# The first mixture of experts: routed blocks of 256 rows instead of 512, one shared block moved ahead of them, and the routing arithmetic moved to earlier steps

## The chip, the cores and the metric

The kernel runs on one core of a Trainium2 chip. The metric is the device time of one execution in microseconds (us); three executions of the kernel before gave 2391.97 to 2394.04, with a median of 2392.15.

## What is computed

The program is a two-layer decoder on a stream `x` of 2048 tokens (16 tiles of 128) of 256 columns. The change touches one of its six parts, the first mixture of experts, here in the reference's own words:

```python
def _L0_ffn_ref(x, gate_w, gate_b, sw1, sb1, sw2, sb2, rw1, rb1, rw2, rb2):
    B, S, D, F, O = (4, 512, 256, 1024, 256)
    E, NS, K = (4, 2, 2)
    weights = jax.nn.softmax(x @ gate_w + gate_b, axis=-1)
    topk_w, topk_i = jax.lax.top_k(weights, K)
    sh = jax.nn.relu(jnp.einsum('bsd,ndf->bsnf', x, sw1) + sb1)
    shared = (jnp.einsum('bsnf,nfo->bsno', sh, sw2) + sb2).sum(axis=2) / NS
    rh = jax.nn.relu(jnp.einsum('bsd,edf->bsef', x, rw1) + rb1)
    eo = jnp.einsum('bsef,efo->bseo', rh, rw2) + rb2
    gathered = jnp.take_along_axis(eo, topk_i[..., None], axis=2)
    routed = (gathered * topk_w[..., None]).sum(axis=2)
    return shared + routed
...
x = x + _L0_ffn_ref(_layernorm(x, axis=-1), ...)
```

Every token goes through two shared experts and through the two best of four routed ones.

## The kernel before

`mixture` (L1223) works in **blocks**: 512 rows (token vectors) times one expert. A block has FT = 8 **steps**, numbered `m` over the whole stage and `f` within a block (0 to 7). In step `m` TensorE makes the up product of 128 hidden columns (6 matmuls with 512 columns into one of three PSUM tiles `e_u`), and then the down product of step `m - 3` (12 matmuls with 256 columns into `e_a`). Each product is three matmuls in single precision, by the high and low halves of both operands (`product`, L84). Between the two, ScalarE takes `e_u` through bias and ReLU into `e_hid` (L1523) and copies the high half of the step before into `e_hid_hi` (L1529); VectorE subtracts to make `e_hid_lo` (L1713). The transposed rows (`e_xnt`) and the weights (`e_w`) are split in the same way.

Before, there are 19 blocks: 4 of the first shared expert (one for each group of 512 tokens), then NR = 11 routed ones, then 4 of the second shared expert. NR is fixed by the worst case, (4096 + 4*511) // 512: each token is routed twice, and each expert's rows are padded to whole blocks. The rows' places are known only at run time:

- `scores`, `probabilities`, `ranks`, `choices` (VectorE, steps 11, 13, 14, 15), `count` (TensorE, step 18) and `places` (VectorE, step 19) work out each token's two rows and each block's expert (`e_row`, `e_owner`).
- GpSimd then scatters the 16 tiles twice into `sorted_in`, with 32 indirect DMAs (L1378). When all have landed, SyncE reads the first block back (`load_rows`, L1338). The read of block i+1 is issued in turn i of SyncE's loop, behind that turn's loads of weights.
- `turn` (L1410) on TensorE transposes a block's rows in steps `f` = 1 and 3 of the block before it; a second transposition waits until VectorE has split the first (`x_low`), since both use the PSUM tile `e_r`.
- A routed block has its own weights: SyncE loads two halves of 1 MB (`load_half`, L1324) and their biases into one buffer `e_raw`, each half when the half of the set before has been split. ScalarE (L1502) and VectorE (L1576) split two parts of each half, one part in each of the steps `f` = 4 to 7. The first up product of the next block waits for the first two parts (`w_split`), its first down product for all four.
- `take` adds the second bias to the output of a block (L1647) and ScalarE's queue stores it to `sorted_out`; for shared blocks it adds into `x` (L1655).
- At the end GpSimd gathers each token's two result rows with 32 indirect DMAs (L1389) after the last store, and `mix` adds them to `x`, a group at a time; groups 2 and 3 are gathered once groups 0 and 1 are mixed.

Each engine's order of work is written out as one loop over `m`; the position of a line in that loop is its position in the engine's queue. In the loop of VectorE, before:

```python
                    if m < STEPS:
                        dve.wait_ge(s["hid_high"], m + 1)
                        nc.vector.tensor_tensor(hid_lo[:, m % RING, :], hid[:, m % HID, :],
                                                hid_hi[:, m % RING, :].bitcast(F32), ALU.subtract).then_inc(s["hid_low"], 1)
                    if n + 1 < NB:
                        if GROUPS <= n + 1 and f in (2, 4):
                            low(n + 1, f // 2 - 1)
```

Semaphores carry everything between engines. The second mixture is a function of its own (`routed_experts`) and isn't touched.

## Time and profile before

| | us |
|---|---|
| median of 3 executions | 2392.15 (2391.97 to 2394.04) |
| the profiled execution | 2393.12 |
| its span in the trace | 2390.9 |
| first mixture, from its first VectorE instruction to the next part's | 862.0 to 1394.2 |
| its up and down products on TensorE | 152 steps |

The trace's times count from the start of the span. The share of TensorE in the whole span is 76%, of VectorE 62%, of ScalarE 50%. Matmuls overlap: the busy time of one (0.40 us with 512 columns) is longer than the distance to the next start, so lengths of work are read from starts, not from busy times. A wait is put down to the instruction that released it.

### The profile page before, as it was taken

Reading aid. Unit: us, or ns where it says so; the run is one execution under the profiler, and the core shown is the slowest. Engines: PE = TensorE matmul, PEld = TensorE weight load, DVE = VectorE, ACT = ScalarE, POOL = GpSimd, SP = SyncE. Lnnn points to the kernel's source line nnn. Section 1 sums busy time; section 2 is a strip of 40 time slices with the busy share of each in tenths; the row PEclk is TensorE's granted clock in tenths of the full one; section 3 lists DMA queues with packets and bytes.
Section 4 is the critical chain, followed back from the end, with each engine's and each line's share of the span. In section 5 each row is a group of like instructions: output and inputs, shape, how many; then the busy total and the mean of one; then the engine's idle time right before and its main releaser. Section 6 shows DMA issues by size and latency. Waiting matters only on the chain. (4 is left out here: it accounts for less than half of the span.)

```text
span 2390.9 us, 32914 instructions
## 1 busy us (share of the span) xinstructions
PE 1828.1 (76%) x12002; PEld 1637.4 (68%) x12002; DVE 1489.0 (62%) x2099; ACT 1186.7 (50%) x2035; POOL 801.3 (34%) x428
## 2 busy tenths in 40 slices
PE   4566657555699979399999969977989439999980
PEld 2445555455699969388888858867889328888880
DVE  4989989899666654145544546657667515454545
ACT  4576757666355544255555423324444225565540
POOL 2988887978100011400000424433333250000005
PEclk8687878777899989699999979998999669999995
DMA  6001000000100011243331240000000133334313
GB/s 214 36 27 36 27 33 30 27 35 18 36 10 9 5 42 43 86 142 123 130 129 71 65 167 1 0 20 27 10 9 0 60 120 133 134 127 148 119 64 105
DMA packets 81982, 156.56 MB, mean 65 GB/s; under 512 B 14352, under 2 KB 61200, under 8 KB 74576
## 3 DMA queue, kind: packets, MB, share of 16 engines
q1 hardware_dynamic: 61856, 124.55, 15.2%
q0 software_dynamic: 6144, 16.79, 2.2%
q10 hardware_dynamic: 13872, 13.76, 1.6%
q8 instruction: 68, 1.11, 0.2%
q14 instruction: 42, 0.34, 0.0%
HBM read 115.10 MB, written 39.98 MB: 65 GB/s over the span
## 5 line engine op out<-in xcount | busy, mean ns | idle before, releaser
L88 PE MATMUL e_a<-e_w_hi,e_hid_lo 128*128 128x256 f32 x1088 | 308.0, 283 | 0.0
L89 PE MATMUL e_a<-e_w_hi,e_hid_hi 128*128 128x256 f32 x1088 | 307.9, 283 | 0.0
L87 PE MATMUL e_a<-e_w_lo,e_hid_hi 128*128 128x256 f32 x1088 | 307.0, 282 | 0.0
L1713 DVE TENSOR_TENSOR e_hid_lo<-e_hid,e_hid_hi 128x512 fp32r<-128x512 f32 x152 | 105.0, 692 | 276.2 <-ACT e_hid_hi L1529 276.1
L384 PE MATMUL m_ps_t<-ident,m_h 128*128 128x128 f32 x512 | 103.0, 367 | 219.4 <-DVE m_h L686 189.3
L384 PEld LDWEIGHTS m_ps_t<-ident,m_h 128*128 128x128 f32 x512 | 81.9, 189 | 232.7 <-DVE m_h L686 201.4
L1523 ACT ACTIVATE e_hid<-e_u,e_b 128x512 f32<-128x512 f32 x152 | 104.9, 690 | 263.8 <-PE e_u L89 263.8
L671 DVE RECIPROCAL m_quot<-m_quot 128x512 f32<-128x512 f32 x64 | 212.8, 3331 | 27.5 <-POOL m_quot L266 27.3
L87 PE MATMUL e_u<-e_xnt_lo,e_w_hi 128*128 128x512 f32 x544 | 222.8, 410 | 5.9 <-DVE e_xnt_lo L1581 4.4
L88 PE MATMUL e_u<-e_xnt_hi,e_w_lo 128*128 128x512 f32 x544 | 216.6, 398 | 0.0
L87 PEld LDWEIGHTS e_a<-e_w_lo,e_hid_hi 128*128 128x128 f32 x1088 | 208.0, 191 | 11.1
L88 PEld LDWEIGHTS e_a<-e_w_hi,e_hid_lo 128*128 128x128 f32 x1088 | 208.0, 191 | 10.4
L89 PE MATMUL e_u<-e_xnt_hi,e_w_hi 128*128 128x512 f32 x544 | 214.6, 395 | 0.0
L89 PEld LDWEIGHTS e_a<-e_w_hi,e_hid_hi 128*128 128x128 f32 x1088 | 207.9, 191 | 0.0
L2226 DVE TENSOR_TENSOR e_hid_lo<-e_hid,e_hid_hi 128x512 fp32r<-128x512 f32 x120 | 83.0, 692 | 187.9 <-ACT e_hid_hi L2103 187.9
L395 PEld LDWEIGHTS m_ps_y<-ident,m_ht 128*128 128x128 f32 x1024 | 157.2, 240 | 8.3 <-issue 8.3
L2097 ACT ACTIVATE e_hid<-e_u,e_b 128x512 f32<-128x512 f32 x120 | 82.5, 690 | 159.8 <-PE e_u L89 148.6
L1930 POOL DMA_INDIRECT e_raw<-sorted_out,e_row x32 | 31.1, 973 | 389.3 <-DMA sorted_out<-e_block_out 380.1
L395 PE MATMUL m_ps_y<-ident,m_ht 128*128 128x128 f32 x1024 | 158.9, 322 | 0.0
L560 ACT ACTIVATE m_ps_e<-m_delta,m_half_rate 128x512 f32<-128x512 f32 x128 | 83.3, 683 | 149.5 <-DVE m_h L686 149.5
L686 DVE TENSOR_TENSOR_SCAN m_h<-m_decay,m_ps_e 128x1024 f32<-128x1024 f32 x64 | 146.3, 2286 | 2.2
L1389 POOL DMA_INDIRECT e_raw<-sorted_out,e_row x32 | 32.3, 1011 | 342.2 <-DMA sorted_out<-e_block_out 322.7
(380 smaller groups left out, 4958.2 us busy)
## 6 DMA issues: line engine op xcount, KB each, us to landing
e_raw<-in_e_W SPq DMA_DIRECT2D x56, 1024.0 KB, 4.8
m_b_all<-m_rows SPq DMA_DIRECT2D x32, 512.0 KB, 3.5
sorted_in<-zeros SPq DMA_DIRECT2D x2, 7680.0 KB, 27.1
e_block_in<-sorted_in SPq DMA_DIRECT2D x26, 512.0 KB, 6.3
sorted_out<-e_block_out ACTq DMA_DIRECT2D x26, 512.0 KB, 3.0
x_context<-in_context SPq DMA_DIRECT2D x16, 256.0 KB, 2.7
e_b<-in_e_b SPq DMA_DIRECT2D x29, 128.0 KB, 5.5
x_stream<-in_x SPq DMA_DIRECT2D x4, 512.0 KB, 5.3
```

The lines of the kernel that those rows point to most:

```text
L87: nc.tensor.matmul(out, lh, rl, start=first, stop=False, skip_group_check=skip)
L88: nc.tensor.matmul(out, ll, rh, start=False, stop=False, skip_group_check=skip)
L89: return nc.tensor.matmul(out, lh, rh, start=False, stop=last, skip_group_check=skip)
L384: last = nc.tensor.transpose(ps_t[:, b // 2, left:left + P], h[:, at, k, c, b * P:(b + 1) * P], ident[:])
L395: last = nc.tensor.matmul(ps_y[:, c, b * P:(b + 1) * P], ht[:, j % 2, b, c * P:(c + 1) * P], ident[:], start=(n == 0 and b == 0), stop=(n ...
L560: last = nc.scalar.activation(ps_e[:, c, :], delta[:, g % 2, c, :], ACT.Tanh, scale=half_rate[:, c, n:n + 1])
L671: nc.vector.reciprocal(quot[:, at, c, :], quot[:, at, c, :]).then_inc(s["half_inverted"], 1)
L686: nc.vector.tensor_tensor_scan(h[:, at, k].rearrange("p c t -> p (c t)"), a, e, 0.0, ALU.mult, ALU.add).then_inc(s["state_ready"], 1)
L1523: nc.scalar.activation(hid[:, m % HID, :], ps_u[m % UP][:], ACT.Relu, bias=b_1[:, weight_set(n) % 4, f:f + 1]).then_inc(s["hid_ready"], 1)
L1713: nc.vector.tensor_tensor(hid_lo[:, m % RING, :], hid[:, m % HID, :], hid_hi[:, m % RING, :].bitcast(F32), ALU.subtract).then_inc(s["hid_l ...
L2097: nc.scalar.activation(hid[:, i % HID, :], ps_u[i % UP][:], ACT.Relu, bias=b_1[:, j, f:f + 1]).then_inc(s["hid_ready"], 1)
L2226: nc.vector.tensor_tensor(hid_lo[:, i % RING, :], hid[:, i % HID, :], hid_hi[:, i % RING, :].bitcast(F32), ALU.subtract).then_inc(s["hid_l ...
```

## The change

- Routed blocks have 256 rows (`BT = 2 * P`): NR = (4096 + 4*255) // 256 = 19. All their tiles, products and copies are half as wide (`tiles_of`); their weights are as large as before, and there are 19 sets of them instead of 11.
- The second shared expert's block for group 0 runs as block 4, ahead of the routed ones. It uses the transposed rows that block 0 left, so nothing is transposed for it. The last three blocks are groups 1 to 3. In all 27 blocks: 8 whole and 19 half.
- Steps of the routing chain: `scores` 10, `probabilities` and `ranks` 11, `choices` 12, `count` and `places` 14; the additions of the shared biases move from steps 5 to 8 to steps 33 to 36.
- The copy and the split of transposed rows (`high`, `low`) stand ahead of the hidden tiles of the same step instead of behind them.
- SyncE loads the weights of set 1 (second shared expert) at the start, without the routing table.
- `mix` of group g at steps 204 + 4g and 205 + 4g, followed by that group's statistics.

```diff
-    BT = core.block_rows
+    BT = 2 * P
-    NB = GROUPS + NR + GROUPS
+    NB = GROUPS + 1 + NR + GROUPS - 1
+    ROUTED = GROUPS + 1
-    SCORES, COUNTS, PLACES = 11, 18, 19
-    MIX = FT * (GROUPS + NR) + FIRST_OUT + 2
+    SCORES, COUNTS = 10, 14
+    MIX = FT * (ROUTED + NR) + FIRST_OUT + 1
...
+        def tiles_of(n):
+
+            return BT // P if is_routed(n) else GB
+        def group_of(n):
+
+            return n if n < GROUPS else 0 if n == GROUPS else n - NR - GROUPS
+        def turned_in(n):
+
+            return n + 1 < NB and n + 1 > GROUPS
...
+                load_set(1, slice(1, 2))
                 sp.wait_ge(s["table_ready"], 1)
                 for i in range(NR):
                     e = sp.value_load(owner[0:1, i:i + 1], min_val=0, max_val=E - 1)
-                    load_set(i + 1, bass.ds(e + shared, 1))
+                    load_set(i + 2, bass.ds(e + shared, 1))
...
-                    if GROUPS <= n + 1 < NB and f in (1, 3):
+                    if turned_in(n) and f in (1, 3):
                         turn(n + 1, f // 2)
...
+                    if turned_in(n) and f in (2, 4):
+                        high(n + 1, f // 2 - 1)
                     if m < STEPS:
                         ac.wait_ge(s["up_ready"], m + 1)
...
+                    if m == SCORES:
+                        scores()
+                    if turned_in(n) and f in (2, 4):
+                        low(n + 1, f // 2 - 1)
                     if m < STEPS:
                         dve.wait_ge(s["hid_high"], m + 1)
...
+                    if m == SCORES + 1:
+                        probabilities()
+                        ranks()
                     if m == SCORES + 2:
-                        probabilities()
-                    if m == SCORES + 3:
-                        ranks()
-                    if m == SCORES + 4:
                         choices()
-                    if m == PLACES:
+                    if m == COUNTS:
                         places()
```

VectorE around steps 2 to 5 of a routed block. Before: the subtraction for the transposed rows (`e_xnt_lo`) comes behind the hidden tile of its own step, and between two block boundaries there are eight hidden tiles of 512 columns.

```order
L1713 TENSOR_TENSOR e_hid_lo<-e_hid,e_hid_hi 128x512 x3
L1581 TENSOR_TENSOR e_xnt_lo<-e_r,e_xnt_hi 128x512
L1713 TENSOR_TENSOR e_hid_lo<-e_hid,e_hid_hi 128x512
L1647 TENSOR_TENSOR e_block_out<-e_a,e_b 128x512 x2
L1713 TENSOR_TENSOR e_hid_lo<-e_hid,e_hid_hi 128x512
L1581 TENSOR_TENSOR e_xnt_lo<-e_r,e_xnt_hi 128x512
L1576 TENSOR_TENSOR e_w_lo<-e_raw,e_w_hi 128x1024
L1713 TENSOR_TENSOR e_hid_lo<-e_hid,e_hid_hi 128x512
L1576 TENSOR_TENSOR e_w_lo<-e_raw,e_w_hi 128x1024
```

The same place of the change:

```order
L1738 TENSOR_TENSOR e_hid_lo<-e_hid,e_hid_hi 128x256 x2
L1602 TENSOR_TENSOR e_xnt_lo<-e_r,e_xnt_hi 128x256
L1738 TENSOR_TENSOR e_hid_lo<-e_hid,e_hid_hi 128x256 x2
L1669 TENSOR_TENSOR e_block_out<-e_a,e_b 128x512
L1602 TENSOR_TENSOR e_xnt_lo<-e_r,e_xnt_hi 128x256
L1738 TENSOR_TENSOR e_hid_lo<-e_hid,e_hid_hi 128x256
L1596 TENSOR_TENSOR e_w_lo<-e_raw,e_w_hi 128x1024
L1738 TENSOR_TENSOR e_hid_lo<-e_hid,e_hid_hi 128x256
L1596 TENSOR_TENSOR e_w_lo<-e_raw,e_w_hi 128x1024
```

The first split of rows now stands behind two hidden tiles instead of three, and all tiles of rows are half as wide; the splits of the weights (`e_w_lo`) keep their width of 1024.

ScalarE in steps 4 to 6 of a routed block of the change, where the parts of the next block's weights are copied:

```order
L1524 ACTIVATE e_xnt_hi<-e_r 128x256
L1547 ACTIVATE e_hid<-e_u,e_b 128x256
L1554 ACTIVATE e_hid_hi<-e_hid 128x256
L1519 ACTIVATE e_w_hi<-e_raw 128x1024
L1547 ACTIVATE e_hid<-e_u,e_b 128x256
L1554 ACTIVATE e_hid_hi<-e_hid 128x256
L1519 ACTIVATE e_w_hi<-e_raw 128x1024
```

The copy of the rows is ahead of the hidden tile of its step; before, it stood behind `e_hid_hi` (and was 512 wide, as the two hidden tiles were).

## Rows read from the trace of the kernel before

**Rows 1.** The waits view of TensorE, first mixture: us in total, times, longest.
```profile
PE e_r L1410 <- DMA e_block_in<-sorted_in: 35.8, 1, 35.8
...
PE e_r L1410 <- DVE e_xnt_lo L1581: 21.0, 16, 1.6
```

**Rows 2.** The timeline of TensorE: start us, us busy, line, operation, idle before.
```profile
931.17 0.40 PE L87 MATMUL e_u<-e_xnt_lo,e_w_hi 128*128 128x512 f32 x1
...
932.56 0.28 PE L87 MATMUL e_a<-e_w_lo,e_hid_hi 128*128 128x256 f32 x1
...
933.99 0.40 PE L87 MATMUL e_u<-e_xnt_lo,e_w_hi 128*128 128x512 f32 x1
...
956.98 0.28 PE L89 MATMUL e_a<-e_w_hi,e_hid_hi 128*128 128x256 f32 x1
993.01 1.11 PE L1410 MATMUL e_r<-ident,e_block_in 128*128 128x128 f32 x4 [35.76 <-DMA e_block_in<-sorted_in]
```

**Rows 3.** Windows: length, each engine's busy us (count), TensorE clock, DMA share, GB/s.
```profile
959.00:961.00 2.00, 0.00 (x0) 0.00 (x0) 0.00 (x0) 0.00 (x0) 1.70 (x2) 1.00 0.37 135
961.00:963.00 2.00, 0.00 (x0) 0.00 (x0) 0.00 (x0) 0.00 (x0) 1.39 (x3) 0.55 0.19 68
...
996.00:999.00 3.00, 3.00 (x15) 2.84 (x14) 0.69 (x1) 1.69 (x3) 0.00 (x0) 0.54 0.00 0
...
1100.00:1200.00 100.00, 94.84 (x613) 85.92 (x612) 49.92 (x64) 58.00 (x89) 0.00 (x0) 1.00 0.39 135
```

**Rows 4.** The timeline of VectorE, routing chain and the step after it.
```profile
931.20 0.20 DVE L1608 TENSOR_SCALAR e_chosen<-e_rank 128x64 bf16<-128x64 f32 x1
...
946.12 0.18 DVE L1634 CAST e_row<-e_row_f 128x32 uint32<-128x32 f32 x1
...
957.11 0.69 DVE L1713 TENSOR_TENSOR e_hid_lo<-e_hid,e_hid_hi 128x512 fp32r<-128x512 f32 x1 [2.13 <-ACT e_hid_hi L1529]
```

**Rows 5.** The timeline of GpSimd and the DMA queue of SyncE, scatter and first reads.
```profile
947.24 1.23 POOL L1378 DMA_INDIRECT sorted_in<-e_y,e_row  x1 [71.14 <-DVE e_row L1634]
...
989.18 0.94 SPq L1338 DMA_DIRECT2D e_block_in<-sorted_in  x2
```

**Rows 6.** The timeline of ScalarE in step 4 of a routed block.
```profile
1055.05 0.69 ACT L1523 ACTIVATE e_hid<-e_u,e_b 128x512 f32<-128x512 f32 x1 [3.52 <-PE e_u L89]
1055.64 0.62 ACT L1529 ACTIVATE e_hid_hi<-e_hid 128x512 fp32r<-128x512 f32 x1
1056.16 0.59 ACT L1506 ACTIVATE e_xnt_hi<-e_r 128x512 fp32r<-128x512 f32 x1
1056.64 1.06 ACT L1502 ACTIVATE e_w_hi<-e_raw 128x1024 fp32r<-128x1024 f32 x1
```

**Rows 7.** VectorE's last split of a set, and the read of rows behind it.
```profile
1018.36 1.22 DVE L1576 TENSOR_TENSOR e_w_lo<-e_raw,e_w_hi 128x1024 fp32r<-128x1024 f32 x1
...
1020.51 0.42 SPq L1338 DMA_DIRECT2D e_block_in<-sorted_in  x1
```

**Rows 8.** Groups by form, whole execution: the nearest operations with 256 columns.
```profile
L1050 ACT ACTIVATE x_q_all<-x_f,x_b_scaled 128x256 f32<-128x256 f32 x32 | 13.4, 470 | 25.6 <-PE x_f L89 25.6
...
L1201 DVE TENSOR_TENSOR x_mixed_lo<-x_p,x_mixed_hi 128x256 fp32r<-128x256 f32 x32 | 13.4, 418 | 7.8 <-ACT x_mixed_hi L1082 7.8
```

**Rows 9.** DMA issues from 1100 to 1200 us: count, KB each, median us to landing.
```profile
e_raw<-in_e_W SPq DMA_DIRECT2D x8, 1024.0 KB, 4.7
...
e_block_in<-sorted_in SPq DMA_DIRECT2D x4, 512.0 KB, 6.6
e_b<-in_e_b SPq DMA_DIRECT2D x4, 128.0 KB, 5.5
```

**Rows 10.** Timelines of ScalarE's queue, GpSimd and VectorE at the stage's end.
```profile
1307.23 0.38 ACTq L1558 DMA_DIRECT2D sorted_out<-e_block_out  x1
...
1310.41 0.99 POOL L1389 DMA_INDIRECT e_raw<-sorted_out,e_row  x1 [322.70 <-DMA sorted_out<-e_block_out]
...
1390.72 1.29 DVE L1655 SCALAR_TENSOR_TENSOR x_stream<-e_a,x_stream 128x512 f32<-128x512 f32 x2 [3.21 <-PE e_a L89]
```

More of the change, by code:

```diff
@@ L1246, in is_routed, with turns_to @@
     def is_routed(n):
-        return GROUPS <= n < GROUPS + NR
+        return ROUTED <= n < ROUTED + NR
+    def tiles_of(n):
+        return BT // P if is_routed(n) else GB
+    def group_of(n):
+        return n if n < GROUPS else 0 if n == GROUPS else n - NR - GROUPS
+    def turns_to(n, k):
+        return KT * (n if n < GROUPS else n - 1) + k
     with ExitStack() as ctx:
@@ L1342, in _ @@
                 load_half(0, slice(0, 1), 1)
-                for t, a in ((before, w[f"{name}_before"]), (upper, w["e1_upper"]), (levels, w["e1_levels"][:, 0:E, :]),
-                             (numbers, w["e1_numbers"][:, 0:NR, 0:E])):
+                for t, a in ((before, w[f"{name}_before"]), (upper, w["e1_upper"]), (levels, w["e0_levels"]),
+                             (numbers, w["e0_numbers"])):
                     sp.dma_start(t[:], a).then_inc(s["small_loaded"], 16)
                 sp.dma_start(b_r[:], w[f"{name}_br"].partition_broadcast(P)).then_inc(s["small_loaded"], 16)
-                sp.dma_start(b_2[:, 3, :], w[f"{name}_b2"][1:2].squeeze(0).partition_broadcast(P)
-                             ).then_inc(s["small_loaded"], 16)
+                load_set(1, slice(1, 2))
                 sp.wait_ge(s["table_ready"], 1)
@@ L1405, in turn @@
                     if b >= GROUPS:
-                        pe.wait_ge(s["x_low"], KT * b + k)
+                        pe.wait_ge(s["x_low"], turns_to(b, k))
                     elif KT * b + k >= 5:
                         pe.wait_ge(s["x_low"], KT * b + k - 2)
-                    for t in range(GB):
+                    for t in range(tiles_of(b)):
                         last = nc.tensor.transpose(bank(b, k)[:, t * P:(t + 1) * P], source[:, t, k * P:(k + 1) * P], ident[:])
@@ L1450, in _ @@
                         for k in range(KT):
-                            last = product(nc, ps_u[m % UP][:], [a[:, k, f * P:(f + 1) * P] for a in w_1[weight_set(n) % 2]],
-                                           [a[:, k, :] for a in xnt[n % XR]], k == 0, k == KT - 1)
+                            last = product(nc, ps_u[m % UP][:, 0:tiles_of(n) * P], [a[:, k, f * P:(f + 1) * P] for a in w_1[weight_set(n) % 2]],
+                                           [a[:, k, 0:tiles_of(n) * P] for a in xnt[n % XR]], k == 0, k == KT - 1)
                         last.then_inc(s["up_ready"], 1)
@@ L1463, in _ @@
                         pe.wait_ge(s["hid_low"], d + 1)
-                        for t in range(GB):
+                        for t in range(tiles_of(n2)):
                             acc = ps_a[n2 % 2][t // 2][:, (t % 2) * DM:(t % 2 + 1) * DM]
@@ L1518, in _ @@
                     n, f = divmod(m, FT)
+                    if m == SCORES + 2:
+                        ac.wait_ge(s["excess_ready"], 1)
+                        nc.scalar.activation(excess[:], excess[:], ACT.Exp).then_inc(s["exp_ready"], 1)
+                    if turned_in(n) and f in (2, 4):
+                        high(n + 1, f // 2 - 1)
                     if m < STEPS:
@@ L1546, in _ @@
                         copy_logits(3)
-                    if m == SCORES + 1:
-                        ac.wait_ge(s["excess_ready"], 1)
-                        nc.scalar.activation(excess[:], excess[:], ACT.Exp).then_inc(s["exp_ready"], 1)
-                    if GROUPS <= n + 1 < NB and f in (2, 4):
-                        high(n + 1, f // 2 - 1)
                     if changes(n) and f >= 4:
@@ L1642, in take @@
                     if is_routed(n):
-                        i = n - GROUPS
+                        i = n - ROUTED
                         if i >= 2:
                             dve.wait_ge(s[f"out_stored_{i % 2}"], 16 * (i // 2))
-                        for h in range(2):
+                        for h in range(BT // P // 2):
                             last = nc.vector.tensor_tensor(
@@ L1651, in take @@
                     else:
-                        g = n % (GROUPS + NR)
+                        g = group_of(n)
                         for h in range(2):
@@ L1661, in shared_bias @@
                     xg = x[:, GB * g:GB * g + GB, :]
-                    link(nc.vector.scalar_tensor_tensor(out=xg, in0=b_2[:, 2, :].unsqueeze(1).to_broadcast([P, GB, DM]),
+                    link(nc.vector.scalar_tensor_tensor(out=xg, in0=b_sum[:].unsqueeze(1).to_broadcast([P, GB, DM]),
                                                         scalar=1.0 / shared, in1=xg, op0=ALU.mult, op1=ALU.add))
@@ L1734, in _ @@
                         take(r)
-                        if GROUPS + NR <= r:
+                        if not is_routed(r):
                             dve.wait_ge(s["acc_taken"], r + 1)
-                            if r > GROUPS + NR:
-                                statistics(r - GROUPS - NR)
+                        if r == NB - 1:
+                            statistics(GROUPS - 1)
                     for g in range(GROUPS):
                         for c in range(TOP):
-                            if m == MIX + 3 * g + c:
+                            if m == MIX + 4 * g + c:
                                 mix(g, c)
-                                if c == TOP - 1 and g == 0:
+                                if c == TOP - 1 and g + 1 < GROUPS:
                                     statistics(g)
@@ L2658, in constants @@
     at["e1_numbers"] = np.broadcast_to(np.arange(blocks, dtype=np.float32)[:, None], (P, blocks, 8))
+    at["e0_levels"] = np.broadcast_to(np.arange(TILES * SEQ // 256, dtype=np.float32) * 256, (P, 4, TILES * SEQ // 256))
+    blocks = (2 * TILES * SEQ + 4 * 255) // 256
+    at["e0_numbers"] = np.broadcast_to(np.arange(blocks, dtype=np.float32)[:, None], (P, blocks, 4))
     for name, n in (("e0", 4), ("e1", 8)):
```

65 lines of the change are left out of this document (34 added, 31 removed).

## The prediction

> **What bounds the stage now.** I read the waits first, then the windows, then the timelines of single engines. The reader should see three things. First, TensorE stands still once for 35.8 us: it wants to transpose the first routed rows at the end of step 25 and they arrive at 993.01 [rows 1, 2]. Second, a wait of up to 1.6 us comes back with the second transposition of every block, 21.0 us over 16 times [rows 1]. Third, between these waits TensorE is the bound: from 1100 to 1200 us it is busy for 94.8 us, VectorE for 49.9, ScalarE for 58.0, and the DMA engines have a share of 0.39 [rows 3]. So a cheaper row on TensorE counts in full, until another engine or the weights' way becomes the bound.
>
> **A ledger of the stage, before.** An up product takes 931.17 to 932.56 = 1.39 us, a down product 932.56 to 933.99 = 1.43, a step 2.82 [rows 2]. At 957.25 (956.98 plus most of that matmul) up products 0 to 25 and down products 0 to 22 are done. Left are 126 x 1.39 + 129 x 1.43 = 359.6 us. VectorE takes the last output at 1390.72 [rows 10], 433.4 us after 957.25. The gap is 35.8; after it the clock is at its lower level (1.2 of 2.4 GHz) until about 998.8 [rows 3], which costs half of 5.8 = 2.9. The rest, 35.1 us, goes to the transpositions of 15 blocks: 2.34 each, of which 1.3 are the wait [rows 1] and 1.05 are work.
>
> **1. Fewer rows.** From the same point 38 up and 41 down products are whole, 152 of each are half. A half up product is 6 matmuls of 256 columns; a down product today is 12 of them in 1.43, so 0.715 for either half. Sum: 52.8 + 58.6 + 217.4 = 328.8, against 359.6: **-30.8 us**. Bounds: half of a whole up product (0.695) would give 3 more; 0.75 would take back 11.
>
> **2. The gap.** The row numbers are ready at 946.3 [rows 4]; `places` comes five steps earlier, 14.1 us, so at 932.2. The chain ahead of it fits: `ranks` ends at 931.4 in step 14 [rows 4] and now in step 11, and `count` waits in TensorE's queue only until step 14. From row numbers to the first read it took 989.18 - 946.3 = 42.9 [rows 4, 5]; the scatter is done at 975.1. TensorE now wants the rows in step 33, at 957.25 + 8 x 2.82 = 979.8. The scatter would be in time, but the read stands in SyncE's queue behind the second half of set 2, which waits for the last split of set 1. VectorE starts hidden tile 24 at 957.11 [rows 4], so tile 31 at 976.85; its split follows 0.6 later and takes 1.22 [rows 7]: 978.7. The read is issued 0.93 after such an end (1019.58 to 1020.51) [rows 7]: 979.6. It lands after 6.6 us for 512 KB behind 1 MB [rows 9]; for 256 KB I take 5.8, with bounds of 3.8 (993.0 less 989.18, nothing ahead) and 7. TensorE waits until 985.4: **5.6 us instead of 35.8, -30.2**. The clock was still at 1.00 from 959 to 961 and fell in the window after it [rows 3], some 4 us into the gap; a wait of 5.6 passes that point, so I keep the 2.9 us of low clock; without it the time is 2.9 lower. The moved shared block costs nothing in itself: it leaves the end of the stage.
>
> **3. Transpositions.** The split of the first transposed rows now stands one hidden tile earlier on VectorE; the work needs about 0.8 us on ScalarE and VectorE, and TensorE comes for it 2.9 us after (two half steps), so the wait of 1.3 goes. Left is work: 3 whole blocks x 1.05 and 19 halves x 0.5 = 12.7, against 35.1: **-22.4 us**. If the wait stayed in half blocks it would give back up to 19 x 1.3 = 25.
>
> **4. A new wait, at block boundaries.** The splitting of weights isn't halved, and it is due after half the time. Let 0 be the end of up product f = 4. TensorE wants the next block's first up product after seven half products, at 5.0 us. It needs the second part's split. On ScalarE a start follows the one before it after 0.59 (hidden), 0.52 (high half) [rows 6] and 0.95 (1.06 less the same overlap of 0.1) for weights. With 256 columns a hidden tile takes 0.470 instead of 0.69 [rows 6, 8], 0.22 less, so I take 0.37 and 0.30. The chain: 0.07 handoff, hidden 0.37, high 0.30, weights 0.95, hidden 0.37, high 0.30, weights 0.95, hidden 0.37, high to its end 0.40; then on VectorE the low half 0.34 (0.418 [rows 8] less overlap) and the split 1.22 [rows 7], with 0.06 for two handoffs: 5.7. TensorE waits 0.7 and needs about 0.2 to be refilled. There are 19 such boundaries: **+17.1 us**. Bounds: 0 (if handoffs overlap more), and 1.5 a boundary, 28, if a copy of 256 columns saves only half of what I took. Before, the same split ended well ahead of its use: it isn't in the waits.
>
> The Trainium skill, VectorE: DVE Perf Modes, section on the TRN2 errata, speaks against small tiles: a fixed cost per instruction, 172 + N cycles from PSUM and 224 + N from SBUF on ScalarE, hence its advice of 512 elements or more. By its figures a hidden tile would be an estimated 0.36 us and a high half 0.40, the chain 0.3 shorter and the sum 6 us lower; the trace has 0.47 for such a tile from PSUM, so the sum goes by the trace.
>
> **5. The reload of weights.** The buffer's second half must be split, reloaded and landed within a block. From the copy of its first part to the end of its last split I count 5.0 us by the durations above, then 0.03 + 0.52 to the issue of the bias and 5.5 to its landing [rows 9]: 11.1 us in all. A half block takes 16 x 0.715 + 0.5 + 0.9 = 12.8. So it is hidden, with 1.7 us to spare: **0**. The DMA traffic of a block is two halves of 1 MB, the bias and its rows in and out: 3.1 MB in 24.9 us (8 x 2.82 + 2.34) before, 2.7 MB in 12.8 now, so a share of about 0.6 where it was 0.39 [rows 3]. If landings take more than 7.2 us instead of 5.5, this loop sets the time.
>
> **6. The end.** 16 gathers of groups 2 and 3 now start when groups 0 and 1 are mixed, at steps 205 and 209. The store of the last routed block to the first gather takes 3.2 us [rows 10], and a gather 1.3. Counted from step 197, group 3's eight are landed after about 54.3 us; its two mixings end at 58.5, and TensorE's last product at 57.4: **+1.1 us**. The routing chain and the biases themselves lie beside TensorE's products: VectorE has 2.82 us for each step and spends at most 4.9 us once, in step 11, with a slack of two steps before TensorE needs the tile.
>
> **Sum.** -30.8 - 30.2 - 22.4 + 17.1 + 1.1 = -65.2 us. The profiled execution took 2393.12, which gives 2327.9. The median is 0.97 below it: **2327 us**. A measurement of this kernel tells about 0.2% (4.8 us) from no change.
>
> **The rivals.**
>
> A, the forecast, 50%: TensorE bound, a wait near 0.9 us at each boundary.
>
> B, no new wait, 15%: the chain of part 4 ends in time. For it: my sum is over the limit by only 0.7 us. Against it: every member of that chain is a row. 2327 - 17 = 2310.
>
> C, a half block is set by ScalarE or by the reload, at about 14 us, 28%. For it: a transfer queued behind 1 MB took 2.8 us longer than alone [rows 2, 5, 9]; the same on the bias makes the loop of part 5 13.9 us, 1.1 above 12.8. Against it: weight halves are issued some 3 us apart, and 1 MB lands in 4.7. 19 x 1.1 = 21: 2348. The Trainium skill, DMA: Bandwidth & Descriptors, section on latency and other measured facts, gives the access latency of HBM as 0.2 us on average and 2 at high load; by an estimate from that a landing of 5.5 would become 7.3, just at the point where this case begins, and no row here shows that load.
>
> D, slower than before, 3%: the same loop decides from 12.8 us on, and eats all when a half block takes over 12.8 + 65.2 / 19 = 16.2 us, that is when the bias lands after 10.6 us instead of 5.5. At 17 us a block: 2327 + 80 = 2407. The 19 sets instead of 11 speak for it; the free half of the DMA engines against it.
>
> E, the gap isn't closed, 4%: the first rows come some 15 us late (a table or scatter later than counted). 2327 + 15 = 2342.
>
> The range is 2306 to 2350: A and B with their bounds, and C up to its price. Faster by over 0.2% 0.95, within 0.2% 0.02, slower 0.03.
>
> **What the profile after would show.** Part 1: half up and down products that start 0.715 us apart; 140 whole steps' worth of hidden tiles instead of 152. Part 2: one wait of TensorE for the read of rows, near 5.6 us instead of 35.8, ended by a DMA, and a clock below 1.00 behind it. Part 3: the wait of TensorE for the split of transposed rows gone from the second transposition. Part 4: 19 waits of `e_u` for the split of weights (`e_w_lo`), together 10 to 20 us, and a period of 12.8 us from one routed block to the next; a period of 12 would be B, of 14 with ScalarE waiting for the weights' DMA C. Part 6: an end of the stage near 1329 instead of 1394. The prediction is wrong if routed blocks wait for weights' loads, or if ScalarE is busy without a pause and TensorE waits for hidden tiles.

## The result, and the profile after

The changed kernel takes 2327.56 us (median of 4 executions, 2323.24 to 2329.13), the kernel before 2392.06 in the same comparison: a ratio of 0.9727, 95% interval 0.971 to 0.9743. The profiled execution took 2329.13 us, its span is 2327.3. The forecast was 2327, and 2327.9 for the profiled execution.

Executions of one kernel lie 3 to 12 us apart, the part outside the mixture differs by up to 5.7 us between the profiled executions below, and one median of the kernel before was 2392, another 2396. So I read each run by the stage too: from the mixture's first VectorE instruction (`ln`, L96) to the next part's. It was 862.03 to 1394.17 = 532.1 us before and is 862.86 to 1330.45 = 467.6 us now: -64.5 us, and the ledger said -65.2. The part ahead of the mixture took 0.8 us longer in this execution, so every time below stands 0.8 later than the prediction's.

First the waits (engine, what waits, for what: us in total, times, longest), from 860 to 1360 us of the kernel after:

```profile
PEld e_u L87 <- DVE e_w_lo L1596: 16.7, 19, 1.1
PE e_u L87 <- DVE e_w_lo L1596: 12.8, 19, 0.9
...
PE e_r L1426 <- DMA e_block_in<-sorted_in: 6.1, 1, 6.1
...
PE e_r L1426 <- DVE e_xnt_lo L1602: 1.4, 1, 1.4
```

Against [rows 1]: the wait for the first routed rows is 6.1 us instead of 35.8, the 16 waits for the split of transposed rows (21.0 us) are one of 1.4, and 19 waits for the split of weights are new. The one that is left ends at 881.62, among the first transpositions of the stage, where the kernel before waits too (1.6 us): of its 16 waits only 15, together 19.4 us, stood at the second transposition of a block. The windows tell the rest (length, busy us of PE, PEld, DVE, ACT and POOL, clock, DMA share, GB/s):

```profile
977.00:983.00 6.00, 3.47 (x24) 3.01 (x22) 2.86 (x4) 1.68 (x3) 1.72 (x2) 0.95 0.90 308
983.00:987.00 4.00, 0.40 (x3) 0.40 (x3) 0.00 (x0) 0.00 (x0) 0.00 (x0) 0.50 0.68 240
987.00:991.00 4.00, 4.00 (x15) 3.43 (x14) 0.00 (x0) 1.49 (x3) 0.00 (x0) 0.50 0.00 0
991.00:995.00 4.00, 4.00 (x23) 3.69 (x23) 2.25 (x3) 1.08 (x3) 0.00 (x0) 0.79 0.00 0
995.00:1000.00 5.00, 5.00 (x33) 4.50 (x32) 3.47 (x4) 2.91 (x6) 0.00 (x0) 1.00 0.01 3
...
1100.00:1200.00 100.00, 95.35 (x785) 93.93 (x784) 70.19 (x117) 80.83 (x172) 0.00 (x0) 1.00 0.65 222
```

From 1100 to 1200 us TensorE is as busy as in [rows 3], while VectorE went from 50 to 70, ScalarE from 58 to 81 and the DMA share from 0.39 to 0.65: the half blocks spend the other engines' slack. TensorE's timeline at a block boundary (start, length, then in brackets the idle time ahead):

```profile
1109.82 0.28 PE L87 MATMUL e_u<-e_xnt_lo,e_w_hi 128*128 128x256 f32 x1
...
1110.54 0.28 PE L87 MATMUL e_a<-e_w_lo,e_hid_hi 128*128 128x256 f32 x1
...
1111.14 0.28 PE L89 MATMUL e_a<-e_w_hi,e_hid_hi 128*128 128x256 f32 x1
1112.08 0.39 PE L87 MATMUL e_u<-e_xnt_lo,e_w_hi 128*128 128x256 f32 x1 [0.67 <-DVE e_w_lo L1596]
1112.30 0.28 PE L88 MATMUL e_u<-e_xnt_hi,e_w_lo 128*128 128x256 f32 x1
```

A half product takes 0.72 us (1109.82 to 1110.54). The next block's first matmul would have started at 1111.26; it starts at 1112.08, 0.82 late, and the second start follows after 0.22 instead of 0.12. VectorE shows what it waited for:

```profile
1108.85 0.43 DVE L1738 TENSOR_TENSOR e_hid_lo<-e_hid,e_hid_hi 128x256 fp32r<-128x256 f32 x1 [0.26 <-ACT e_hid_hi L1554]
1109.19 1.22 DVE L1596 TENSOR_TENSOR e_w_lo<-e_raw,e_w_hi 128x1024 fp32r<-128x1024 f32 x1
1110.46 0.43 DVE L1738 TENSOR_TENSOR e_hid_lo<-e_hid,e_hid_hi 128x256 fp32r<-128x256 f32 x1
1110.81 1.22 DVE L1596 TENSOR_TENSOR e_w_lo<-e_raw,e_w_hi 128x1024 fp32r<-128x1024 f32 x1
```

The second part's split ends at 1112.03. The period of a routed block is 12.87 us (SyncE issues the first half of a set at 1099.35, 1112.21 and 1125.08).

### The profile page after: what moved, and what is told of

Read it like the earlier page. It is cut to its first block and busy times, and to the rows that moved or that the text cites. A ratio compares the mean times of both kernels' runs of the same rounds, so it can differ in the third digit from the quotient of the medians.

```text
span 2327.3 us, 33943 instructions
## 1 busy us (share of the span) xinstructions
PE 1802.5 (77%) x12222; PEld 1633.0 (70%) x12222; DVE 1528.8 (66%) x2210; ACT 1231.3 (53%) x2213; POOL 805.8 (35%) x428
## 5 line engine op out<-in xcount | busy, mean ns | idle before, releaser
L88 PE MATMUL e_a<-e_w_hi,e_hid_lo 128*128 128x256 f32 x1040 | 294.6, 283 | 0.0
L87 PE MATMUL e_u<-e_xnt_lo,e_w_hi 128*128 128x512 f32 (+1 forms) x672 | 242.7, 361 | 18.6 <-DVE e_w_lo L1596 12.8
L88 PE MATMUL e_u<-e_xnt_hi,e_w_lo 128*128 128x512 f32 (+1 forms) x672 | 233.2, 347 | 0.0
L89 PE MATMUL e_u<-e_xnt_hi,e_w_hi 128*128 128x512 f32 (+1 forms) x672 | 231.8, 345 | 0.0
L1738 DVE TENSOR_TENSOR e_hid_lo<-e_hid,e_hid_hi 128x256 fp32r<-128x256 f32 (+1 forms) x216 | 108.8, 504 | 174.8 <-ACT e_hid_hi L1554 172.6
L2248 DVE TENSOR_TENSOR e_hid_lo<-e_hid,e_hid_hi 128x512 fp32r<-128x512 f32 x120 | 83.0, 692 | 187.7 <-ACT e_hid_hi L2125 187.7
L1547 ACT ACTIVATE e_hid<-e_u,e_b 128x256 f32<-128x256 f32 (+1 forms) x216 | 116.0, 537 | 139.9 <-PE e_u L89 137.8
L2119 ACT ACTIVATE e_hid<-e_u,e_b 128x512 f32<-128x512 f32 x120 | 82.7, 691 | 159.2 <-PE e_u L89 159.2
L1952 POOL DMA_INDIRECT e_raw<-sorted_out,e_row x32 | 31.2, 976 | 389.1 <-DMA sorted_out<-e_block_out 379.9
L87 PEld LDWEIGHTS e_u<-e_xnt_lo,e_w_hi 128*128 128x128 f32 x672 | 129.2, 192 | 32.5 <-DVE e_w_lo L1596 16.7
```

What stands on the lines that cost most here:

```text
L87: nc.tensor.matmul(out, lh, rl, start=first, stop=False, skip_group_check=skip)
L88: nc.tensor.matmul(out, ll, rh, start=False, stop=False, skip_group_check=skip)
L89: return nc.tensor.matmul(out, lh, rh, start=False, stop=last, skip_group_check=skip)
L1547: nc.scalar.activation(hid[:, m % HID, cols], ps_u[m % UP][:, cols], ACT.Relu, bias=b_1[:, weight_set(n) % 4, f:f + 1]).then_inc(s["hid_re ...
L1738: nc.vector.tensor_tensor(hid_lo[:, m % RING, cols], hid[:, m % HID, cols], hid_hi[:, m % RING, cols].bitcast(F32), ALU.subtract).then_inc ...
L2119: nc.scalar.activation(hid[:, i % HID, :], ps_u[i % UP][:], ACT.Relu, bias=b_1[:, j, f:f + 1]).then_inc(s["hid_ready"], 1)
```

## The experiments

The stage is measured as above, in the profiled execution of each run; ratios are against the kernel before on the same chip.

| run | median us | ratio (95%) | stage us |
|---|---|---|---|
| before | 2392.06 | | 532.1 |
| after | 2327.56 | 0.9727 (0.971 to 0.9743) | 467.6 |
| e_full_blocks | 2346.01 | 0.9795 (0.977 to 0.982) | 481.8 |
| e_shared_behind | 2348.21 | 0.9808 (0.9789 to 0.9827) | 484.9 |
| e_route_late | 2332.36 | 0.9743 (0.9727 to 0.9758) | 473.4 |
| e_order_back | 2363.35 | 0.9869 (0.9851 to 0.9887) | 502.7 |
| e_early_split | 2317.96 | 0.9687 (0.9671 to 0.9703) | 455.5 |
| e_spread | 2334.17 | 0.9748 (0.9731 to 0.9765) | 472.9 |
| e_reload_more | 2337.50 | 0.9749 (0.9726 to 0.9773) | 473.4 |
| e_rows_first | 2327.12 | 0.971 (0.9694 to 0.9726) | 461.9 |
| e_spread_two | 2342.71 | 0.9779 (0.976 to 0.9797) | 481.3 |
| e_split_rows | 2310.19 | 0.9654 (0.964 to 0.9668) | 448.7 |
| e_split_rows_places | 2305.08 | 0.9626 (0.9611 to 0.9641) | 444.2 |

**e_full_blocks: the rest of the change with whole blocks.**

```diff
-    BT = 2 * P
+    BT = 4 * P
```
(and the constants `e0_levels`, `e0_numbers` for 512 rows).

> The change with routed blocks of 512 rows again (11 blocks, 4 levels), everything else of it kept: shared block ahead, routing pulled together, high and low parts of x ahead of the hidden tiles. My ledger: the 304 half products of 0.715 us become 176 of 1.42 us (+31), the 19 waits of 0.9 us at the block boundaries vanish as in the kernel before (-17), 19 pairs of transposition groups of 0.5 become 11 of 1.05 (+2): 2327.6 + 16 = 2343 us (2339 to 2348). The gap ahead of the first routed block stays near 6 us. Rival (the block is held by ScalarE or the reload, not by TensorE): with twice the time per set of weights there is no such hold, the boundary costs vanish and more, and the time lies at or below 2335. If the half blocks were worth the whole of their 31 us: 2358.

The stage is 14.2 us longer; 16 were expected. The boundary wait is gone (0.3 us, once), TensorE is busy for 100 of the 100 us from 1100, and a block takes 23.44 us (1122.82 to 1146.26). 11 x 23.44 = 257.8 stands against 19 x 12.87 = 244.5, 13.3 us apart. The first rows, now 512 KB, are waited for 7.2 us instead of 6.1. So half blocks are worth 14 us of the 64.5, not the 31 that their saved rows are worth; the rest goes to 19 boundaries.

**e_shared_behind: the shared block back behind the routed ones.** `ROUTED = GROUPS`, with the block order, sets and steps of `mix` of the kernel before (the shared biases are added in steps 26 to 29).

> The change with the shared block put back behind the routed ones (block order of the kernel before, half blocks and the early routing kept). TensorE then has done the last product of the fourth block near 957.5 us and the first routed rows land where they did, near 986.5: a wait of 29 us instead of 6.1, and the low clock after it costs about the same 3 us. 2327.6 + 23 = 2350 us (2347 to 2354). Rival: the 32 scatter issues take 45 us in the changed kernel instead of 40.7 because the other engines are busy beside them; then those that fall into the idle stretch after 957 take 0.96 us each, the scatter ends 2 to 3 us earlier, and the time is 2347 or 2348. If the block ahead did not fill the wait but only moved it: 2328.

The stage is 17.3 us longer. TensorE waits 23.3 us, not 29: the first read now meets empty DMA queues. It is issued at 976.56 and TensorE starts at 979.31, 2.8 us later; in the kernel after that takes 6.0 (980.59 to 986.60).

```profile
976.56 0.90 SPq L1355 DMA_DIRECT2D e_block_in<-sorted_in  x2
```
```profile
PE e_r L1427 <- DMA e_block_in<-sorted_in: 23.3, 1, 23.3
```

The shared block lets TensorE work 22.5 us longer before it needs the rows (counted from the start of each stage), but the wait shrinks by 17.2 only. The other 5.3 us went to what the block covers: counted in the same way the read is issued 2.0 us later beside it, which the rival had said (2 to 3 us), and takes 3.3 longer. What slowed the scatter is told in the last section.

**e_route_late: the routing chain late.**

```diff
-    SCORES, COUNTS = 10, 14
+    SCORES, COUNTS = 11, 18
```

> The changed kernel with the routing chain back at its old steps (scores at 11, counting at 18): row numbers ready 13 to 14 us later, about 946.5 instead of 932.7. My ledger: the scatter ends 13.5 us later and TensorE waits that much longer for the first rows. The end is brought nearer by what the runs so far showed: with nothing in the queue beside it the read lands 2.8 instead of 5.9 us after its issue (-3), and scatter issues beside an idle TensorE take 0.96 instead of 1.25 us (-1 to -2). Wait 6 + 13.5 - 4.5 = 15 us, kernel 2327.6 + 9 = 2337 (2334 to 2342). Rival (the pull-forward is worth its whole 13.5 us): 2341. If it had been covered already: 2328.

The stage is 5.8 us longer, below my range. The row numbers are ready 11.5 us later (943.78 in a stage that begins 0.45 us earlier, against 932.70), not 13.5: the old chain had `places` one step behind `count`, this edit doesn't. The read landed at 993.46, behind 13.2 us of waiting instead of 6.1, +7.1. The read took 2.8 us instead of 6.0, since the weights' load had long landed. The other 1.3 us of the 7.1 came back through the clock: behind this wait it stayed at its lower level for 2.8 us of work (993.46 to 996.28), in the kernel after for 6.1 (986.60 to about 992.7). Pulling the chain together alone is thus worth some 6 us here, since part of its lead had been lost to the crowded read.

**e_order_back: copies and splits of transposed rows behind the hidden tile.** `high` and `low` moved below `e_hid_hi` and `e_hid_lo` of the same step, in ScalarE's and VectorE's programs.

> The change with the high and low parts of the next block's x behind the hidden tile of the same step again, as before. My theory of step 3: the second group of transpositions then waits for the low part of the first, 1.3 us in each of the 19 blocks: +25 us at most, 2352. Less if the shorter half tiles bring the low part sooner: by their rows (0.47, 0.41 and 0.43 us, half of those of the full tiles) the wait may be 0.3 to 0.7 us, +6 to +13, 2334 to 2341. Rival (the order costs nothing in half blocks, since TensorE is ahead of ScalarE there anyway and waits at the boundary in any case): 2327 to 2329, with the boundary waits shrunk by what the transpositions wait more.

+35.1 us, above my upper bound and far above both lower cases. The block period is 14.54 us (1109.44 to 1124.00 is one, 1124.00 to 1138.54 the next). Two waits of TensorE make it up:

```profile
1122.46 0.28 PE L89 MATMUL e_a<-e_w_hi,e_hid_hi 128*128 128x256 f32 x1
1123.87 0.38 PE L87 MATMUL e_u<-e_xnt_lo,e_w_hi 128*128 128x256 f32 x1 [1.13 <-DVE e_w_lo L1596]
...
1129.81 0.28 PE L89 MATMUL e_a<-e_w_hi,e_hid_hi 128*128 128x256 f32 x1
1131.12 0.41 PE L1426 MATMUL e_r<-ident,e_block_in 128*128 128x128 f32 x2 [1.04 <-DVE e_xnt_lo L1602]
```

The transpositions start 1.19 us late, about what I had for it (1.3). The boundary starts 1.29 us late instead of 0.82; that the cause is the copy of rows, which now stands in the chain that ends in the weights' split, is read from the order and not tested by itself. 1.19 + 0.47 = 1.66 a block, 31.5 in 19. The waits from 940 us on show the rest:

```profile
PE e_r L1426 <- DVE e_xnt_lo L1602: 23.7, 22, 1.3
```

There are 22 and not 19: the three whole blocks behind the routed ones are transposed in the same order, and wait 1.3 us each, 3.9 us; 31.5 + 3.9 = 35.4 against the 35.1 measured. One order of instructions served two waits and three more blocks, and I had bounded it by one wait in 19.

**e_early_split: the weights' splits one step earlier.**

```diff
-                    if changes(n) and f >= 4:
-                        weights_high(weight_set(n + 1), f - 4)
+                    if changes(n) and 3 <= f < 7:
+                        weights_high(weight_set(n + 1), f - 3)
```
(the same for `weights_low`).

> The four weight splits of a block one step earlier on ScalarE and VectorE (f from 3 to 6 instead of 4 to 7). Theory: the 19 waits of 0.9 us are the chain of the second split part behind a hidden tile, a matter of order and not of throughput; a step is 1.44 us, more than 0.9, so they vanish: 2327.6 - 17 = 2310 us (2308 to 2314), block period 12.0 us. Rival 1 (ScalarE or VectorE is the real bound, the wait is where it shows): the period stays 12.6 to 12.9 us and the time within 5 us of 2327. Rival 2 (the weights' load, 5 us, now lands too late): waits of e_w_hi for e_raw appear and the time is 2327 or more.

-12.1 us where 17 were expected, period 12.27 (1104.27 to 1116.54). Between theory and rival 1, nearer to the theory: the wait is the chain, not throughput, but one step didn't take it all. The second part still ended 0.3 us late; VectorE's step 3 also holds the take of the block before (L1669, 0.68 us), step 4 the low part of the rows, which I take for the reason:

```profile
PEld e_u L87 <- DVE e_w_lo L1596: 5.3, 19, 0.4
```

**e_spread: the splits at steps 0, 1, 5 and 6.**

> The four weight splits of a block at f = 0, 1, 5, 6 instead of 4, 5, 6, 7. One step earlier (f = 3 to 6) took 0.6 of the 0.9 us away: the second part then still ended 0.3 us late, since VectorE's step f = 3 also holds the take of the block before and the step f = 4 the low part of x. With parts 0 and 1 at f = 0 and 1 they end five steps before the boundary: no wait for e_w_lo at all, block period 11.95 us, 19 x 0.9 = 17 us; besides, the first routed expert's weights are loaded by 965 us, long before the read of the first rows, which then lands 3 us sooner. 2327.6 - 17 - 3 = 2307 us (2304 to 2311). Rival 1 (ScalarE, 84% busy, is the next bound): two splits in the first two steps put hid_high late, TensorE waits for e_hid_lo or e_hid there, and the period stays at 12.2 to 12.9, the time 2312 to 2327. Rival 2 (only the boundary goes, the read is as slow as before): 2310.

5.3 us slower than the change, so my theory was wrong, and not by rival 1 as I wrote it. The boundary wait is gone, and the one that part 3 had removed is back: the split at f = 1 stands ahead of the copy of transposed rows at f = 2, and the second transpositions wait for it (e_split_rows, with nothing ahead of that copy, has no such wait). From 1000 to 1260 us:

```profile
PE e_r L1427 <- DVE e_xnt_lo L1603: 21.0, 18, 1.4
```

The first rows didn't land sooner either (wait 5.4 us): their weights' second half was issued at 974.93, into the tail of the scatter, and the read was only issued at 981.50.

**e_reload_more: half as much again to load per block.**

```diff
                     sp.dma_start(raw[half][:], w[f"{name}_{name_w}"][expert].squeeze(0)).then_inc(sem, 16)
+                    if q >= 3:
+                        sp.dma_start(spare, source[:, 0:1024].rearrange("p (a b) -> p a b", a=2)).then_inc(sem, 16)
```
(`spare` is the unused half of `block_in` or `block_out`, `source` the same weights; the waits count 16 more per set.)

> The changed kernel with half as much again to load for each block: beside each half of a routed expert's weights (1 MB) 512 KB more are loaded into spare memory, and the split waits for both. Traffic per block 2.9 MB becomes 3.9 MB, the DMA share of 0.65 should go to about 0.88. By my step 5 the reload is hidden as long as a half lands within 7.2 us; it took 4.8, and 512 KB more behind it makes that 7.2 to 7.5: at the edge, 2327 to 2335 us, with waits of e_w_hi for e_raw of 0 to 0.4 us a block. Theory of rival C (the reload or its contention already holds part of the period): the time grows with the traffic at once, 19 x 2.4 = 45 us, 2373. If a load's time is set by latency and not by bytes: 2327 to 2328.

+5.8 us in the stage (the median, 2337.50, is 2.5 above my range) at a DMA share of 0.84 and 292 GB/s (1100 to 1200 us). The bias that closes a half landed after 7.1 us instead of 5.1, and ScalarE began to wait for it, 15 times:

```profile
ACT e_w_hi L1523 <- DMA e_b<-in_e_b: 26.8, 15, 3.2
...
PE e_a L87 <- DVE e_hid_lo L1742: 5.1, 6, 1.4
```

TensorE lost 5.1 us to it and the boundary wait stayed at 12.9 us. The single blocks show where the edge lies: of the 19 biases the six that landed after 7.6, 8.0, 8.2, 8.2, 8.4 and 8.8 us are each followed by one of TensorE's six waits, of 0.3 to 1.4 us, and the thirteen that landed after 5.9 to 7.2 us by none. So rival C's edge is real, it lies where part 5 put it (7.2 us), and the changed kernel, with 5.1, is 2 us short of it. That the reload holds part of the period (+45 us) is refuted.

**e_rows_first: the first rows' read ahead of the weights' second half.**

```diff
-                    load_set(i + 2, bass.ds(e + shared, 1))
+                    load_half(i + 2, bass.ds(e + shared, 1), 0)
                     if i == 0:
                         sp.wait_ge(s["sorted_ready"], 16 * TOP * TILES)
                         load_rows(0)
+                    load_half(i + 2, bass.ds(e + shared, 1), 1)
```

> The change with one DMA moved on SyncE's queue: the first two reads of gathered rows are issued ahead of the load of the second half of the first routed expert's weights, instead of 1.2 us behind it. My reading: in the changed kernel the read is issued at 980.59 us, when the last scatter has landed, and takes 5.9 us beside the 1 MB load issued at 979.36; with the shared block behind (nothing in the queue before the read) the same read took 2.8 us (976.56 to 979.31). So the read is not issued earlier but lands about 3 us sooner: TensorE's wait 6.1 becomes 3, the time 2324 to 2325 us. Rival 1 (the 5.8 us are the read's own time after a scatter, as in the kernel before): wait still 6 us, 2327 to 2328. Rival 2 (the load, now 1.3 us later, is waited for in turn by ScalarE's split): the gain is given back, 2327.

The wait is 3.0 us, as expected, with the read issued at 980.79: nothing earlier, only landed sooner. The stage is 5.7 us shorter, 3.2 by the wait and the rest by the clock, which in this execution doesn't fall:

```profile
977.00:983.00 6.00, 3.53 (x24) 3.07 (x23) 2.85 (x4) 1.74 (x4) 1.78 (x2) 1.00 0.67 238
983.00:987.00 4.00, 3.50 (x22) 3.20 (x23) 0.33 (x1) 1.59 (x3) 0.00 (x0) 1.00 0.84 326
```

The median, 2327.12, lies above the 2324 to 2325 expected and where both rivals have it. But the kernel before stood at 2396.14 in this comparison, and the ratio of 0.971 has an interval that overlaps the change's: the medians don't decide. The wait does, against both rivals: it is halved, and no wait for the weights took its place. That the clock stays up can't be counted on: in e_split_rows it falls behind a wait as short.

**e_spread_two: two shared blocks ahead.** The splits of e_spread, and `ROUTED = GROUPS + 2`. This kernel leaves out the mixing of the routed rows into groups 2 and 3.

> The splits at f = 0, 1, 5, 6 and two blocks of the second shared expert ahead of the routed ones instead of one (their groups 0 and 1; groups 2 and 3 stay behind). TensorE then has 22.9 us more of other work while the rows are scattered and read: its wait (3 to 6 us) and the low clock behind it (about 3 us) are gone, -6 to -9. But the last routed block ends 14 to 20 us nearer to the end, and the gather of 32 indirect DMAs and the mix take 59 us from the first issue (1271.1) to the end of the stage (1330.45) in the changed kernel, 51 without its waits for the mix: the end of the stage is then set by the gather, +8 to +15 against e_spread. Sum 2309 to 2322, most likely 2315, with GpSimd and VectorE last. Rival (the gather runs into slack): 2300 us.

8.3 us more in the stage than e_spread (2 to 15 were expected), though work is left out. The wait for the first rows is gone, but GpSimd's last gather is issued at 1337.30, and VectorE, done at 1327.7 with all that is left of its work, stands still until the next part begins:

```profile
1326.31 1.41 DVE L1706 BATCH_NORM_STATS2 stats<-x_stream 128x6 f32<-128x256 f32 x4
1344.18 0.19 DVE L96 TENSOR_TENSOR ln<-stats 128x16 f32<-128x16 f32 x1 [16.46 <-PEq L67]
```

The gather ends last, as expected. A second block ahead fills 3 to 6 us of gap and uncovers more at the end; with the mixing, which then comes behind the gather, it would be slower still.

**e_split_rows: splits at steps 2, 3, 5 and 6, and the read first.**

> Two edits together, each priced by a run before it. (1) The splits at f = 2, 3, 5, 6: in front of the step's high and low part nothing is put at f = 0 and 1 (that was what e_spread paid 1.1 us a block for, as a wait of the second transpositions for x_low), and parts 0 and 1 end a step earlier than in e_early_split, where 0.3 us of the boundary wait were left. Theory: no wait for e_w_lo and none for x_low, block period 11.9 to 12.0 us instead of 12.87, the stage 17 us shorter. (2) The first rows' read ahead of the weights' second half (e_rows_first: wait 6.1 to 3.0, no low clock behind it, stage 461.9 instead of 467.6 us). Stage 445 us, whole kernel 2305 us (2302 to 2311). Rival (ScalarE or VectorE, 84 and 73% busy, bind as soon as the boundary wait is gone): period 12.2 or more with waits of e_a for e_hid_lo, stage 450 or more, 2310 to 2316.

Stage 448.7, 18.9 us shorter than the change, 445 expected; median 2310.19, inside the range and near its upper end, where the rival's range begins. The period decides between them: 12.02 us (1099.45 to 1111.47), not 12.2 or more. Neither of the two waits is in the list; TensorE is busy for 100.00 of the 100 us from 1100. The wait for rows is 2.8 us. But the low clock that I had left out is back, as the windows show:

```profile
983.00:984.00 1.00, 0.28 (x2) 0.28 (x3) 0.00 (x0) 0.00 (x0) 0.00 (x0) 0.54 1.10 398
984.00:986.00 2.00, 2.00 (x7) 1.61 (x7) 0.00 (x0) 0.38 (x1) 0.00 (x0) 0.50 0.92 384
986.00:987.00 1.00, 1.00 (x6) 0.86 (x5) 0.00 (x0) 0.15 (x1) 0.00 (x0) 0.75 0.72 248
```

It costs about half of the 2.8 us from 983.72 to 986.5, 1.4 us, behind a wait shorter than that of e_rows_first, where it didn't fall. And the reload comes near its edge: ScalarE waits for a bias five times.

```profile
ACT e_w_hi L1521 <- DMA e_b<-in_e_b: 4.2, 5, 1.3
```

**e_split_rows_places: `places` on VectorE one step earlier too** (`if m == COUNTS - 1`).

> The same, and VectorE computes the row numbers one step earlier (places at step 13 instead of 14; TensorE's counting stays where it is and is done 1.4 us before). Row numbers 2.1 us earlier, the scatter 2.1 us earlier, TensorE's wait for the first rows 3.0 to 0.9 us: stage 443, kernel 2 us below e_split_rows, 2303. Rival (the first weights' load or SyncE's queue now ends last): no change against e_split_rows.

2305.08 us, ratio 0.9626 (0.9611 to 0.9641), 5.1 us below e_split_rows where 2 were expected; the stage is 4.5 us shorter. The intervals of the two just touch. The read is issued at 976.75 and TensorE transposes the first rows at 979.61, 0.2 us late, and the clock stays at 1.00 (in each window from 977 to 996). So of the 4.5 us the wait makes 2.6 and the low clock 1.4; the rest, 0.5, I can't place:

```profile
979.28 0.28 PE L89 MATMUL e_a<-e_w_hi,e_hid_hi 128*128 128x256 f32 x1
979.61 0.44 PE L1428 MATMUL e_r<-ident,e_block_in 128*128 128x128 f32 x2
```

This version beats both kernels, the changed one by some 22 us.

## Why the prediction was right, and where it was not

**1, fewer rows: right.** A half product takes 0.72 us for my 0.715, so 304 of them cost 1.5 us more: -29.3 instead of -30.8.

**2, the gap: the size right, two reasons for it off.** The row numbers were ready at 932.70 (forecast 932.2, plus the shift of 0.8), the wait is 6.1 instead of 5.6. But I had the scatter done at 975.1 and SyncE's queue as what ends last. The 32 issues took 45.2 us instead of 40.5, their last ended at 979.03 and the read went out at 980.59. The scatter ended last: e_rows_first, with the load out of the way, issued the read no earlier (980.79). That my 979.6 by the queue, 980.4 with the shift, fits is luck: the scatter ran 4.7 us over and ended just behind the queue. And 5.8 us for the read was right because it shared the DMA engines with 1 MB, which e_rows_first turned into a gain. The low clock cost 2.7 us (a whole up product behind the wait took 986.94 to 989.65 = 2.71 at the level of 0.50, the down product after it 2.56, and the clock rose near 992.7); I had kept 2.9. My reason for it, that a wait of 5.6 passes the point where the clock fell before, 4 us into the gap, was too simple: the clock fell 2.1 us into a wait in e_split_rows and 5.2 us into one in e_spread, and behind a wait of 6.2 us in e_early_split it was low for 2.9 us of work, which would have cost half as much.

**3, transpositions: the effect right, its bound wrong.** The 1.3 us are gone, and 19 pairs of groups cost 0.43 us each (a period of 12.87, less 16 x 0.72 and 0.92) instead of 0.5. But "if the wait stayed it would give back up to 25" was too low: 35.1 by e_order_back, since the same order also delays the chain of part 4, and the three whole blocks behind wait as well. A bound has to follow a moved instruction into every chain that it stands in.

**4, the new wait: right, the term on which the sum hung.** 0.82 us late and 0.10 of refill = 0.92 at each of 19 boundaries, 17.5 us for 17.1. The rows of ScalarE and VectorE with 256 columns, borrowed from another stage of the kernel before, held:

```profile
L1547 ACT ACTIVATE e_hid<-e_u,e_b 128x256 f32<-128x256 f32 x152 | 71.8, 472 | 40.7 <-PE e_u L89 38.6
...
L1554 ACT ACTIVATE e_hid_hi<-e_hid 128x256 fp32r<-128x256 f32 x152 | 62.5, 411 | 0.0
```

By the table of the Trainium skill, VectorE: DVE Perf Modes, section on the TRN2 errata, these are an estimated 0.36 and 0.40 us. The second agrees, the first doesn't: 0.472 from PSUM, so the measurement decides, and the sum by the page would have been 6 us too low. The experiments also showed how the wait goes away, by order alone (e_early_split in part, e_split_rows wholly), which I had not asked.

**5, the reload: right.** No wait of ScalarE for a routed expert's weights; the DMA share is 0.65 for my "about 0.6" (2.7 MB in 12.8 us against 3.1 MB in 24.9, times 0.39, gives 0.66), weights and biases land after 4.6 to 5.1 us in the median. e_reload_more found the edge where it was put.

**6, the end: right in kind.** TensorE's last matmul ends at 1326.25, and VectorE, still mixing group 3 until 1326.95, takes the output at 1326.99, 0.7 us late. I had said 1.1.

```profile
1323.58 3.37 DVE L1692 SCALAR_TENSOR_TENSOR x_stream<-e_raw,e_gate,x_stream 128x256 f32<-128x256 f32 x8
1326.99 1.29 DVE L1677 SCALAR_TENSOR_TENSOR x_stream<-e_a,x_stream 128x512 f32<-128x512 f32 x2
```

By what was measured the ledger reads -29.3 (rows), -29.7 (gap), -0.2 (clock), -23.8 (transpositions), +17.5 (boundaries) and +0.7 (end), together -64.8 us, against the stage's -64.5.

The rivals: B (no new wait, 2310) needed another order of the splits, which e_split_rows is. C didn't occur, but 2 us more on a landing would have begun it. D is far off: at 0.84 of the DMA engines the kernel was still faster than before. E would have come with a late chain, and by e_route_late for 6 us, not 15.

## What to carry to other kernels

Halving a tile halves the matmuls and not the copies of fixed size between them: look for the chain that keeps its length while its deadline halves (here 5.7 us of work by the forecast, due after 5.0). Move the fixed work early enough for its deadline, but not ahead of the work with the nearest deadline on the same queue; e_spread and e_order_back lost 5 and 35 us to the order of a few instructions. A large load issued just ahead of a small read that everything waits for doubled the read's time here (6.0 us instead of 2.8), and one that fell into the tail of a scatter delayed its end by 3 us.

## What the runs showed of the hardware

**An indirect DMA's issue on GpSimd takes longer beside some instructions of VectorE.** Before, 30 of 32 scatter issues took 0.96 us. After, nearly every second one takes 1.25, in step with VectorE's split of hidden tiles. GpSimd, then VectorE, kernel after:

```profile
945.49 0.96 POOL L1394 DMA_INDIRECT sorted_in<-e_y,e_row  x1 [0.30 <-issue]
946.76 1.31 POOL L1394 DMA_INDIRECT sorted_in<-e_y,e_row  x1 [0.31 <-issue]
948.38 0.96 POOL L1394 DMA_INDIRECT sorted_in<-e_y,e_row  x1 [0.30 <-issue]
949.65 1.18 POOL L1394 DMA_INDIRECT sorted_in<-e_y,e_row  x1 [0.30 <-issue]
```
```profile
946.55 0.69 DVE L1738 TENSOR_TENSOR e_hid_lo<-e_hid,e_hid_hi 128x512 fp32r<-128x512 f32 x1 [1.00 <-ACT e_hid_hi L1554]
949.30 0.69 DVE L1738 TENSOR_TENSOR e_hid_lo<-e_hid,e_hid_hi 128x512 fp32r<-128x512 f32 x1 [2.06 <-ACT e_hid_hi L1554]
```

The issue at 946.76 starts 0.48 us ahead of the end of VectorE's instruction and takes 0.35 longer; that at 949.65 starts 0.34 ahead of the end and takes 0.22 longer. Both are the overlap less about 0.12. A pair then takes 2.8 us, the length of a step, and so each next pair is hit again. Before, the issue at 957.63 started 0.17 us ahead of the end of VectorE's instruction at 957.11 [rows 4] and took 1.00, 0.04 longer; the instruction at 951.46 began inside an issue (951.31 to 952.27), and neither was longer. In e_shared_behind the long issues end when TensorE and VectorE fall idle: the one at 956.14 takes 1.26, the fourteen from 957.70 on 0.96 each. The Trainium skill, SBUF — State Buffer, section on two separate sides, says that VectorE and GpSimd share a pair of ports as an exclusive lock: an instruction of VectorE with two inputs from SBUF, if it started first, blocks one of GpSimd that reads SBUF until it ends. These rows agree in their timing. No run here took VectorE's instruction away and left the rest, so the lock as the cause is argued.

**Loads in the tail of a scatter delay its end.** With 1 MB issued at 974.38 (e_early_split) the last scatter issue ended at 976.87, and the read that waits for all 32 went out at 981.52, 4.7 us later. In e_spread it was 4.1 (977.42 to 981.50), with 1 MB issued at 974.93. With no load issued in the last 10 us the distance was 1.5 us (979.50 to 980.96 in e_split_rows, whose last scatter issue is at 978.25 and takes 1.25), and in the kernel after, where 1 MB was issued 5.2 us ahead of the last issue's end, it was 1.6.

**The clock after a wait.** The granted clock falls to the lower of its two levels behind TensorE's wait for the first rows, but the length of the wait doesn't tell for how long:

| run | wait us | low clock, us of work behind it |
|---|---|---|
| before | 35.8 | 5.8 |
| after | 6.1 | 6.1 |
| e_early_split | 6.2 | 2.9 |
| e_spread | 5.4 | 3.3 |
| e_route_late | 13.2 | 2.8 |
| e_shared_behind | 23.3 | 4.7 |
| e_rows_first | 3.0 | none |
| e_split_rows | 2.8 | 2.8 |

Low clock costs about half its length, so two runs with the same wait can differ by 1.6 us in the stage, or by 3 where it doesn't fall at all, and a difference between stages of that size needs the windows before it gets another reason. What sets the length is open: each row is one execution.
